# Two attention layers: one pair's output product is held in float32 and projected together with the next pair's

## The chip, the cores and the metric

The kernel runs on the 8 cores of one Trainium2 chip, one image per core, with no communication between cores. The metric is the device time in microseconds of the slowest core; a run's time is the median of several executions.

## The reference

Two attention layers follow each other over images of 512 channels and 32 x 32 = 1024 pixels. The first normalises its input by groups; both add their input back. Per layer, shortened:

```python
xn  = group_norm(x)                      # first layer only
qkv = w_qkv @ xn + b_qkv                 # 512 -> 3 x 512, 8 heads of 64 channels
w   = softmax(q.T @ k * 64 ** -0.5)      # 1024 x 1024 for each head
h   = w @ v                              # per head
out = w_proj @ h + b_proj + x            # first layer: divided by sqrt(2)
```

All values are float32.

## The kernel before

**Numbers.** Products of the projections and of the scores are made from split operands: a float32 value is a rounded part (HI) and its remainder (LO), both in the fast format, and a product is three matmuls (HI HI, HI LO, LO HI). ScalarE rounds (it writes the HI part) and GpSimd subtracts to get the LO part. The attention product (`attend`, "pv") uses float32 probabilities and values directly.

**Tiling.** The 8 heads are worked on as 4 pairs, 0 to 3 ("third pair" is pair 2, "last pair" is pair 3). A layer has 32 steps; step 8 p + b makes the scores of pair p for the 128 pixels of block b, both heads. A pair's pixels fall into four quarters of 256 pixels (two steps each). For a score block VectorE takes the row maximum (L593), ScalarE the exponential with the row sum (L468), VectorE the reciprocal (L598), GpSimd scales (L787), and VectorE transposes within 32 x 32 blocks (L609). When a quarter's four score blocks are transposed, SyncE's queue moves the blocks to their places with sixteen transfers (`shuffle`, L287), which wait until the buffer two quarters back is free (`pt_used`). TensorE takes the product with the values three steps later (L389). The last quarter of the last pair is turned on TensorE instead (L374).

**Order.** Each engine runs a fixed list in program order. On TensorE, a step runs `scores(layer, step + 1)` and then the items of `schedule(layer)` for this step. The three score buffers make the scores wait for an exponential (`exp_done`). The items are:

- q, k and v projections of later pairs, placed by the table `QKV`, the last at step 22. They read `xs`, the layer's input in two parts (HI, LO), 4 channel blocks by 1024 pixels.
- `("pv", p, quarter)` at step 8 p + 2 quarter + 5.
- `("proj", p, quarter, part)` at step 8 p + 2 quarter + 8, part 0 ahead of the other items of the step and part 1 behind them. A part is six matmuls of 256 columns. VectorE then adds its 128 x 512 results to `acc` (`add_projection`, L619). Those of the last pair stand in the lists `END_A`, `END_B` and `END_C` after the last step.

So steps 8 to 14 hold projections of pair 0 and steps 16 to 22 those of pair 1, each at every second step. Steps 24 to 30 hold those of pair 2.

All small products (q, k, v, pv, proj) take turns on two PSUM banks; each waits until its bank's contents have been taken away (`small_free`). After a pv product ScalarE writes `o_hi` (L501) and `o_sum` (L502, float32) in its next step, and GpSimd subtracts to `o_lo` (L803, `rest_o`). `project_out` waits for `o_split` and uses the pair's output weights `wo[pair % 2]`. Weights are loaded, rounded (L533) and split (L797) following the list `WEIGHTS`; the output weights of pairs 0 to 3 are treated at steps 5, 11, 18 and 27.

At a layer's end VectorE and GpSimd write the next layer's `xs` from `acc`.

Of the kernel before, what the change touches and what calls it, by code (L numbers as in the profile page):

```python
# [5 lines left out]
F32 = mybir.dt.float32  # L6
F32R = mybir.dt.float32r
ALU = mybir.AluOpType
# [3 lines left out]
P = 128  # L12
# [18 lines left out]
SHUFFLED = QUARTERS - BY_PE  # L31


QKV = ((0, ("v", 0, 1)), (0, ("v", 0, 2)), (1, ("v", 0, 3)), (2, ("k", 1, 0)), (3, ("k", 1, 1)), (3, ("q", 1, 0)), (4, ("v", 1, 0)), (6, ("v", 1, 1)), (6, ("q", 1, 1)),
       (8, ("k", 2, 0)), (10, ("k", 2, 1)), (12, ("q", 2, 0)), (14, ("v", 1, 2)), (16, ("q", 2, 1)), (18, ("v", 1, 3)), (18, ("k", 3, 0)),
       (20, ("k", 3, 1)), (20, ("q", 3, 0)), (22, ("q", 3, 1)))
# [2 lines left out]
def schedule(layer):  # L39

    items = [[] for _ in range(STEPS)]
    at = {(p, quarter): 8 * p + 2 * quarter for p in range(PAIRS) for quarter in range(4)}
    for (p, quarter), scored in at.items():
        if scored + 8 < STEPS - 1:
            items[scored + 8].append(("proj", p, quarter, 0))
    for step, item in QKV:
        items[step].append(item)
    for (p, quarter), scored in at.items():
        if scored + 8 < STEPS - 1:
            items[scored + 8].append(("proj", p, quarter, 1))  # L50
        if scored + 5 < STEPS - 1:
            items[scored + 5].append(("pv", p, quarter))
    return items
# [39 lines left out]
def build(nc, x, w, pm, y):  # L93
# [9 lines left out]
    with ExitStack() as ctx:  # L103
# [59 lines left out]
        to_act = sem("to_act")  # L163
        to_dve = sem("to_dve")
        o_out = sem("o_out")
        o_split = sem("o_split")
        qk_out = sem("qk_out")
        qk_split = sem("qk_split")
# [46 lines left out]
        def w_tile(kind, pair, part):  # L215

            if kind == "v":
                return wv[:, part, :, pair % 2 * P:(pair % 2 + 1) * P]
            return wo[pair % 2][:, part] if kind == "o" else wt[kind][:, part]

        def head_part(key, part):

# [77 lines left out]
        def _(pe):  # L300
# [92 lines left out]
            def project_out(layer, key):  # L393

                _, p, quarter, part = key
                if quarter == 0 and part == 0:

                    pe.wait_ge(w_ready["o"], 1).then_inc(w_ready["o"], -1)
                if part == 0:
                    pe.wait_ge(o_split, 1).then_inc(o_split, -1)  # L400
                out = start_small(layer, key)
                for i in range(2):
                    for n, (wl, o) in enumerate(((HI, o_hi), (HI, o_lo), (LO, o_hi))):
                        last = nc.tensor.matmul(out[:, i * 256:(i + 1) * 256], wo[p % 2][:, wl, 2 * part + i, :], o[:, quarter % 2, :], start=n == 0, stop=n == 2)  # L404
                last.then_inc(to_dve, 1)

            def group_mean(key):
# [44 lines left out]
        def _(act):  # L452
# [42 lines left out]
            def keep_o(layer, key):  # L495

                _, p, quarter = key
                n = bank[layer, key]
                act.wait_ge(to_act, 1).then_inc(to_act, -1)  # L499
                act.sem_inc(pt_used, 1)  # L500
                nc.scalar.activation(o_hi[:, quarter % 2, :], ps_m[n][:, 0:256], ACT.Identity, bias=bias_at(layer, p, 2))  # L501
                own(nc.scalar.activation(o_sum[:, quarter % 2, :], ps_m[n][:, 0:256], ACT.Identity, bias=bias_at(layer, p, 2)))  # L502
                act.sem_inc(small_free[n], 1)
                act.sem_inc(o_out, 1)

            def keep_turned(layer, u):

# [43 lines left out]
            for layer in range(LAYERS):  # L551
                before = BETWEEN
                for step in range(STEPS):
                    inputs = [key for key in before if key[0] in "qkv"]
                    exps(layer, 2 * step)
                    for key in inputs[:1]:
                        take(layer, key)
                    exps(layer, 2 * step + 1)
                    for key in inputs[1:] + [key for key in before if key[0] == "pv"]:
                        take(layer, key)  # L560
                    for n, kind, pair, at in passes(layer):
                        if at + 1 == step:
                            next_stage(n)
                    for n, kind, pair, at in passes(layer):
                        if at == step:

                            act.wait_ge(stage_ready[n % 2], 16).then_inc(stage_ready[n % 2], -16)
                            round_w(kind, pair, stage[n % 2][:], w_hi)
                    before = steps[layer][step]
# [208 lines left out]
        def _(pool):  # L778
# [21 lines left out]
            def rest_o(quarter):  # L800

                pool.wait_ge(o_out, 1).then_inc(o_out, -1)  # L802
                nc.gpsimd.tensor_tensor(o_lo[:, quarter % 2, :], o_sum[:, quarter % 2, :], o_hi[:, quarter % 2, :].bitcast(F32), ALU.subtract).then_inc(o_split, 1)  # L803

            def rest_qk(layer, key):

                pool.wait_ge(qk_out, 1).then_inc(qk_out, -1)
# [23 lines left out]
            for layer in range(LAYERS):  # L831
                before = []
                for step in range(STEPS):
# [3 lines left out]
                        if key[0] in "qk":  # L837
                            rest_qk(layer, key)
                    for key in before:
                        if key[0] == "pv":  # L840
                            rest_o(key[2])
                    for n, kind, pair, at in passes(layer):
                        if at == step:
                            rest_w(kind, pair, stage[n % 2][:])
                            pool.sem_inc(stage_used[n % 2], 1)
# [52 lines left out]
```

## Time and profile before

| | |
|---|---|
| measured, median of 3 runs | 474.61 us (473.6 to 475.35) |
| span of the profiled execution, slowest core (core 3) | 472.3 us |
| spans of the eight cores | 466.2 to 472.3 us |
| mean granted TensorE clock of core 3 | 0.991 |
| busy: TensorE matmuls, VectorE, ScalarE, GpSimd | 426.6, 367.9, 269.8, 254.7 us |
| moved by DMA | 76.13 MB, mean 161 GB/s |

The profile is of one execution on the slowest core. Its own time is known as the span, from its first to its last instruction; the measured times are of other executions, without the profiler, and the median lies 474.61 - 472.3 = 2.3 us above the span. PE is TensorE, DVE VectorE, ACT ScalarE, POOL GpSimd, SP SyncE; a q behind a name (SPq, PEq) is the engine's sequencer. The two layers take about half of the span each: the first layer's steps begin at about 36 us and its last step ends at about 223 us.

### The profile page before, as it was taken

What the parts mean: (1) busy time and instruction counts of PE and PEld (TensorE: products, weight loads), DVE (VectorE), ACT (ScalarE), POOL (GpSimd) and SP (SyncE); (2) the same over time, 40 slices, a digit from 0 to 9 for tenths busy, and PEclk for the clock granted to TensorE, in tenths of its full rate; (3) what the DMA queues carried; (4) which work ended last, traced back from release to release, by engine and by line L of the source; (5) the groups of instructions that cost most, each with busy time, mean ns of one, the idle gap of its engine ahead of it and who ended that gap; (6) DMA issues with size and microseconds to landing.
All of it is one profiled execution on the core that took longest, in us unless ns stands there. A gap on an engine that the chain in (4) does not pass through costs nothing. (4 is left out here: it accounts for less than half of the span.)

```text
span 472.3 us, 9207 instructions; the slowest of 8 cores (466.2 to 472.3 us)
## 1 busy us (share of the span) xinstructions
PE 426.6 (90%) x3012; PEld 319.3 (68%) x3012; DVE 367.9 (78%) x502; ACT 269.8 (57%) x469; POOL 254.7 (54%) x237
## 2 busy tenths in 40 slices
PE   0489999999999999887999999999999999988895
PEld 0368877766777777555778887777677767655584
DVE  3644779798999779999376577889999787999742
ACT  1554677556656556565335667665665555645554
POOL 1063578566646557665245457856664655555501
PEclk9998999999999999999899999999999999999999
DMA  7300289987897688899600039999888865789863
GB/s 207 106 1 1 62 202 223 230 216 188 190 207 185 155 200 195 200 220 224 145 1 1 1 85 236 219 209 205 199 205 196 187 157 133 178 186 212 191 181 109
DMA packets 30718, 76.13 MB, mean 161 GB/s; under 512 B 8656, under 2 KB 9680, under 8 KB 30672
## 3 DMA queue, kind: packets, MB, share of 16 engines
q1 hardware_dynamic: 26928, 68.73, 61.8%
q10 hardware_dynamic: 3744, 6.82, 5.9%
q8 instruction: 24, 0.39, 0.4%
q14 instruction: 22, 0.18, 0.1%
HBM read 10.51 MB, written 2.10 MB: 27 GB/s over the span
## 5 line engine op out<-in xcount | busy, mean ns | idle before, releaser
L787 POOL TENSOR_SCALAR probs<-probs,row_inv 128x1024 f32<-128x1024 f32 x120 | 134.7, 1125 | 141.3 <-POOLq L786 56.0
L468 ACT ACTIVATE probs<-ps_scores,neg_max 128x1024 f32<-128x1024 f32 x120 | 134.0, 1117 | 96.8 <-ACTq L464 96.7
L593 DVE TENSOR_REDUCE neg_max<-ps_scores 128x1 f32<-128x1024 f32 x128 | 153.7, 1202 | 41.3 <-DVEq L592 41.1
L609 DVE STREAM_TRANSPOSE probs_blocks<-probs 128x1024 f32<-128x1024 f32 x120 | 147.5, 1229 | 3.7 <-POOL probs L787 2.0
L389 PE MATMUL ps_small<-probs_t,v_pixels 128*64 128x256 f32 x1024 | 118.7, 386 | 5.6 <-PEq L304 4.4
L358 PE MATMUL ps_scores<-k_heads,q_heads 64*128 64x512 f32 x768 | 106.3, 408 | 9.3 <-ACT probs L468 6.1
L389 PEld LDWEIGHTS ps_small<-probs_t,v_pixels 128*64 128x64 f32 x1024 | 75.0, 138 | 46.0 <-issue 16.9
L358 PEld LDWEIGHTS ps_scores<-k_heads,q_heads 64*128 64x128 f32 x768 | 67.5, 184 | 38.2 <-issue 12.0
L619 DVE TENSOR_TENSOR acc<-ps_small,acc 128x512 f32<-128x512 f32 x64 | 43.3, 677 | 28.7 <-DVEq L617 28.4
L404 PE MATMUL ps_small<-o_hi,w_o 128*128 128x256 f32 x256 | 59.8, 298 | 5.0 <-PEq L304 4.8
L404 PEld LDWEIGHTS ps_small<-o_hi,w_o 128*128 128x128 f32 x256 | 43.6, 188 | 17.8 <-issue 17.3
L326 PE MATMUL ps_small<-xs,w_k 128*128 128x512 f32 x192 | 49.7, 408 | 5.0 <-DVE xs L693 3.5
L340 PEld LDWEIGHTS ps_small<-w_v,xs 128*128 128x128 f32 x384 | 47.9, 195 | 4.8 <-issue 4.8
L340 PE MATMUL ps_small<-w_v,xs 128*128 128x256 f32 x384 | 50.7, 290 | 0.3
L326 PE MATMUL ps_small<-xs,w_q 128*128 128x512 f32 x192 | 47.1, 394 | 0.4
L326 PEld LDWEIGHTS ps_small<-xs,w_k 128*128 128x128 f32 x192 | 36.1, 194 | 15.5 <-issue 4.8
L326 PEld LDWEIGHTS ps_small<-xs,w_q 128*128 128x128 f32 x192 | 35.2, 188 | 9.1 <-issue 2.1
L803 POOL TENSOR_TENSOR o_lo<-o_sum,o_hi 128x256 fp32r<-128x256 f32 x32 | 23.9, 748 | 23.1 <-POOLq L802 23.1
L404 PE MATMUL ps_small<-o_lo,w_o 128*128 128x256 f32 x128 | 36.0, 281 | 0.0
L404 PEld LDWEIGHTS ps_small<-o_lo,w_o 128*128 128x128 f32 x128 | 24.2, 189 | 0.5
L501 ACT ACTIVATE o_hi<-ps_small,per_partition 128x256 fp32r<-128x256 f32 x32 | 15.0, 467 | 15.4 <-ACTq L499 15.4
L468 ACT ACTIVATION_READ_ACCUMULATOR probs<-ps_scores,neg_max 128x1 f32 x120 | 23.0, 192 | 0.0
(66 smaller groups left out, 294.1 us busy)
## 6 DMA issues: line engine op xcount, KB each, us to landing
probs_t<-probs_blocks SPq DMA_DIRECT2D x480, 128.0 KB, 3.1
w_stage<-w ACTq DMA_DIRECT2D x26, 256.0 KB, 4.5
acc<-x SPq DMA_DIRECT2D x8, 256.0 KB, 6.5
probs_t<-w SPq DMA_DIRECT2D x4, 256.0 KB, 8.6
y<-acc SPq DMA_DIRECT2D x4, 256.0 KB, 2.6
y<-acc SPq DMA_DIRECT2D x8, 128.0 KB, 1.9
w_stage<-w SPq DMA_DIRECT2D x2, 256.0 KB, 8.8
per_partition<-pm SPq DMA_DIRECT2D x1, 20.0 KB, 7.1
```

The source lines that it names most:

```text
L326: last = nc.tensor.matmul(out[:], wt[kind][:, wl, k, :], xs[:, xl, k, halves[half]], start=n == 0, stop=n == len(terms) - 1)
L340: last = nc.tensor.matmul(out[:, i * 256:(i + 1) * 256], xs[:, xl, k, pixels], wv[:, wl, k, :], start=m == 0, stop=m == len(terms) - 1)
L358: last = nc.tensor.matmul(ps_s[(first + h) % SLOTS][:, halves[half]], qs[rows, ql, qb * P:(qb + 1) * P], ks[rows, kl, p % 2, halves[half]] ...
L389: last = nc.tensor.matmul(out[h * D:(h + 1) * D, 0:256], vst[:, p, c, h * D:(h + 1) * D], pt[quarter % 2][:, :, c, h, :].rearrange("p a (b ...
L404: last = nc.tensor.matmul(out[:, i * 256:(i + 1) * 256], wo[p % 2][:, wl, 2 * part + i, :], o[:, quarter % 2, :], start=n == 0, stop=n == 2)
L468: nc.scalar.activation(probs_of(layer, u), ps_s[n % SLOTS][:], ACT.Exp, bias=neg_max[:, u % 2:u % 2 + 1], accum_out=row_sum[:, u % 2:u % 2 ...
L501: nc.scalar.activation(o_hi[:, quarter % 2, :], ps_m[n][:, 0:256], ACT.Identity, bias=bias_at(layer, p, 2))
L593: nc.vector.tensor_reduce(neg_max[:, u % 2:u % 2 + 1], ps_s[(2 * layer * STEPS + u) % SLOTS][:], AX_X, ALU.max, negate=True).then_inc(max_ ...
L609: done = nc.vector.transpose(blocks[g % 3][:, :, :, u % 2, u // 2 % 2, :].rearrange("p t c i -> p c t i"), probs_of(layer, u).rearrange("p ...
L619: add = nc.vector.tensor_tensor(at, ps_m[n][:].rearrange("p (c q) -> p c q", c=2), at, ALU.add)
L787: nc.gpsimd.tensor_scalar(probs_of(layer, u), probs_of(layer, u), row_inv[:, u % 8:u % 8 + 1], 1.0, ALU.mult, ALU.mult).then_inc(probs_rea ...
L803: nc.gpsimd.tensor_tensor(o_lo[:, quarter % 2, :], o_sum[:, quarter % 2, :], o_hi[:, quarter % 2, :].bitcast(F32), ALU.subtract).then_inc( ...
```

## The change

Pair 1 (`HELD`) no longer goes through `o_hi`, `o_sum` and `o_lo`. ScalarE writes its attention product once, in float32, over the values of pair 0 (`vst[:, 0]`), which are no longer read by then. When the last q projection (step 22) has read `xs`, ScalarE rounds all four quarters with one instruction of 128 x 1024 into `xs` (step 23), and GpSimd subtracts one quarter in each of steps 23 to 26. The projections of pair 1 in steps 16 to 22 go away, with their additions; those of pair 2 in steps 24, 26, 28 and 30 have six terms instead of three. Since the output weights of pairs 1 and 2 are then needed together, those of pair 3 go into a part of `xs` too.

```diff
+HELD = 1
+HELD_ROUND, HELD_REST = 23, (23, 24, 25, 26)
...
-        if scored + 8 < STEPS - 1:
+        if p != HELD and scored + 8 < STEPS - 1:
             items[scored + 8].append(("proj", p, quarter, 0))
...
-        if scored + 8 < STEPS - 1:
+        if p != HELD and scored + 8 < STEPS - 1:
             items[scored + 8].append(("proj", p, quarter, 1))
...
+        def wo_part(pair, part):
+            if pair == PAIRS - 1:
+                return xs[:, part, :, HALF:HALF + P]
+            return wo[pair % 2][:, part]
+        def held(part, quarter):
+            return xs[:, part, quarter, 0:256]
+        def held_sum(quarter):
+            return vst[:, 0].rearrange("p c m -> p (c m)")[:, quarter * 256:(quarter + 1) * 256]
...
                 _, p, quarter, part = key
+                both = p == HELD + 1
                 if quarter == 0 and part == 0:
-                    pe.wait_ge(w_ready["o"], 1).then_inc(w_ready["o"], -1)
+                    pairs = 2 if both else 1
+                    pe.wait_ge(w_ready["o"], pairs).then_inc(w_ready["o"], -pairs)
                 if part == 0:
                     pe.wait_ge(o_split, 1).then_inc(o_split, -1)
+                    if both:
+                        pe.wait_ge(held_split, 4 * layer + quarter + 1)
+                terms = [(p, HI, o_hi[:, quarter % 2, :]), (p, HI, o_lo[:, quarter % 2, :]), (p, LO, o_hi[:, quarter % 2, :])]
+                if both:
+                    terms = [(HELD, HI, held(HI, quarter)), (HELD, HI, held(LO, quarter)), (HELD, LO, held(HI, quarter))] + terms
                 out = start_small(layer, key)
                 for i in range(2):
-                    for n, (wl, o) in enumerate(((HI, o_hi), (HI, o_lo), (LO, o_hi))):
-                        last = nc.tensor.matmul(out[:, i * 256:(i + 1) * 256], wo[p % 2][:, wl, 2 * part + i, :], o[:, quarter % 2, :], start=n == 0, stop=n == 2)
+                    for n, (pair, wl, o) in enumerate(terms):
+                        last = nc.tensor.matmul(out[:, i * 256:(i + 1) * 256], wo_part(pair, wl)[:, 2 * part + i, :], o, start=n == 0, stop=n == len(terms) - 1)
...
+                if p == HELD:
+                    own(nc.scalar.activation(held_sum(quarter), ps_m[n][:, 0:256], ACT.Identity, bias=bias_at(layer, p, 2)))
+                    act.sem_inc(small_free[n], 1)
+                    return
...
+            def round_held():
+                nc.scalar.activation(xs[:, HI, :, 0:256], vst[:, 0].rearrange("p (q c) m -> p q (c m)", q=4), ACT.Copy).then_inc(held_out, 1)
...
                     for key in inputs[1:] + [key for key in before if key[0] == "pv"]:
                         take(layer, key)
+                    if step == HELD_ROUND:
+                        round_held()
...
+            def rest_held(layer, quarter):
+                pool.wait_ge(held_out, layer + 1)
+                nc.gpsimd.tensor_tensor(held(LO, quarter), held_sum(quarter), held(HI, quarter).bitcast(F32), ALU.subtract).then_inc(held_split, 1)
...
-                        if key[0] == "pv":
+                        if key[0] == "pv" and key[1] != HELD:
                             rest_o(key[2])
+                    if step in HELD_REST:
+                        rest_held(layer, HELD_REST.index(step))
```

## Rows read from the trace of the kernel before

**Rows 1.** TensorE's busy time over the span (page, part 1).

```profile
PE 426.6 (90%) x3012; PEld 319.3 (68%) x3012; DVE 367.9 (78%) x502; ACT 269.8 (57%) x469; POOL 254.7 (54%) x237
```

**Rows 2.** Windows, the first layer: length, busy by engine, clock, DMA share, GB/s.

```profile
161.25:175.59 14.34, 14.28 (x94) 10.27 (x92) 10.79 (x15) 8.61 (x15) 8.90 (x9) 1.00 0.75 182
...
187.00:197.24 10.24, 8.76 (x70) 5.84 (x68) 9.95 (x15) 6.60 (x12) 7.03 (x8) 1.00 0.86 197
197.24:208.11 10.87, 8.76 (x68) 6.41 (x68) 10.87 (x15) 6.07 (x11) 6.83 (x8) 1.00 1.03 216
...
225.34:230.60 5.26, 5.26 (x33) 3.29 (x34) 0.00 (x0) 0.00 (x0) 1.06 (x1) 0.69 0.91 212
```

**Rows 3.** TensorE's timeline, steps 2 to 6, the first layer: start, length (us), work.

```profile
54.71 1.66 PE L358 MATMUL ps_scores<-k_heads,q_heads 64*128 64x512 f32 x12
...
59.24 1.66 PE L358 MATMUL ps_scores<-k_heads,q_heads 64*128 64x512 f32 x12
...
66.49 1.66 PE L358 MATMUL ps_scores<-k_heads,q_heads 64*128 64x512 f32 x12
...
76.33 1.65 PE L358 MATMUL ps_scores<-k_heads,q_heads 64*128 64x512 f32 x12
...
83.72 1.66 PE L358 MATMUL ps_scores<-k_heads,q_heads 64*128 64x512 f32 x12
```

**Rows 4.** TensorE's timeline, steps 18, 20 and 22 of the first layer.

```profile
146.94 1.65 PE L358 MATMUL ps_scores<-k_heads,q_heads 64*128 64x512 f32 x12
...
155.26 0.28 PE L404 MATMUL ps_small<-o_hi,w_o 128*128 128x256 f32 x1
...
156.06 1.65 PE L358 MATMUL ps_scores<-k_heads,q_heads 64*128 64x512 f32 x12
...
161.25 1.65 PE L358 MATMUL ps_scores<-k_heads,q_heads 64*128 64x512 f32 x12
...
170.41 1.65 PE L358 MATMUL ps_scores<-k_heads,q_heads 64*128 64x512 f32 x12
...
175.59 1.65 PE L358 MATMUL ps_scores<-k_heads,q_heads 64*128 64x512 f32 x12
...
181.81 1.65 PE L358 MATMUL ps_scores<-k_heads,q_heads 64*128 64x512 f32 x12
```

**Rows 5.** TensorE's timeline, step 20 of the second layer.

```profile
383.45 1.65 PE L358 MATMUL ps_scores<-k_heads,q_heads 64*128 64x512 f32 x12
...
392.57 1.65 PE L358 MATMUL ps_scores<-k_heads,q_heads 64*128 64x512 f32 x12
```

**Rows 6.** VectorE's timeline, two row maxima of the first layer's last pair.

```profile
196.99 1.20 DVE L593 TENSOR_REDUCE neg_max<-ps_scores 128x1 f32<-128x1024 f32 x1
...
199.31 1.19 DVE L593 TENSOR_REDUCE neg_max<-ps_scores 128x1 f32<-128x1024 f32 x1
```

**Rows 7.** Page, part 5: shapes, count, busy us, mean ns, idle before.

```profile
L619 DVE TENSOR_TENSOR acc<-ps_small,acc 128x512 f32<-128x512 f32 x64 | 43.3, 677 | 28.7 <-DVEq L617 28.4
...
L803 POOL TENSOR_TENSOR o_lo<-o_sum,o_hi 128x256 fp32r<-128x256 f32 x32 | 23.9, 748 | 23.1 <-POOLq L802 23.1
```

**Rows 8.** ScalarE's rounding of one weight tile, grouped by shape.

```profile
L533 ACT ACTIVATE w_o<-w_stage 128x512 fp32r<-128x512 f32 x8 | 5.0, 622 | 0.7 <-ACTq L567 0.7
```

**Rows 9.** TensorE's timeline, last pair of the first layer; idle before in brackets.

```profile
202.38 1.66 PE L358 MATMUL ps_scores<-k_heads,q_heads 64*128 64x512 f32 x12 [0.94 <-ACT probs L468]
...
225.34 5.27 PE L389 MATMUL ps_small<-probs_t,v_pixels 128*64 128x256 f32 x32 [2.76 <-PEq L304]
```

**Rows 10.** TensorE's timeline, the same product in the second layer.

```profile
445.38 3.67 PE L389 MATMUL ps_small<-probs_t,v_pixels 128*64 128x256 f32 x32 [0.84 <-PEq L304]
```

**Rows 11.** SyncE's sixteen issues of one quarter: ns min/median/max, first, last.

```profile
L287 SPq DMA_DIRECT2D probs_t<-probs_blocks x16: 507/578/1431, 177.2 to 187.3; - x16
```

**Rows 12.** The same view for the quarter two later.

```profile
L287 SPq DMA_DIRECT2D probs_t<-probs_blocks x16: 507/577/1309, 199.5 to 209.5; - x16
```

**Rows 13.** GpSimd's timeline, step 23 of the first layer.

```profile
186.34 1.28 POOL L808 TENSOR_TENSOR q_heads<-qk_sum,q_heads 128x512 fp32r<-128x512 f32 x1
```

More of the change, by code:

```diff
@@ L165, in build @@
         o_out = sem("o_out")
+        held_out = sem("held_out")
+        held_split = sem("held_split")
         o_split = sem("o_split")
@@ L218, in w_tile @@
                 return wv[:, part, :, pair % 2 * P:(pair % 2 + 1) * P]
-            return wo[pair % 2][:, part] if kind == "o" else wt[kind][:, part]
+            if kind == "o":
+                return wo_part(pair, part)
+            return wt[kind][:, part]
+        def wo_part(pair, part):
[6 more added lines that the diff above has]
+            return vst[:, 0].rearrange("p c m -> p (c m)")[:, quarter * 256:(quarter + 1) * 256]
         def head_part(key, part):
```

## The prediction

> **What bounds the kernel now.** I first read the busy times. TensorE is busy 90% of the span [rows 1], which is an average, so I then cut the attention steps of one layer into windows. They show two regimes. In steps 19 and 20 TensorE fills 14.28 of 14.34 us, while VectorE has 3.5 us to spare. In the last pair's steps it is the other way round: in the window of 10.87 us TensorE is busy 8.76 and VectorE all 10.87, and the transfer engines are full too (share 1.03) [rows 2]. The same matmuls are therefore dear in one place and nearly free in the other. I took TensorE's timeline for the exact price, then the waits and the queue of the transfers for what comes late next.
>
> **1. TensorE's work that leaves steps 16, 18, 20 and 22.** I call a step the stretch from one pair of scores to the next: twelve score matmuls and the items of that step. Before the change, step 18 takes 156.06 - 146.94 = 9.12 us, step 20 takes 9.16 and step 22 takes 6.22 [rows 4]. Step 16 holds the same work as step 22 (two parts of a projection and one q half), so I give it 6.22 as well. The trace also has steps without a projection. Scores and one k half take 4.53 us, scores with a k and a q half 7.25, scores with a v part and a q half 7.39 [rows 3]. These are what the four steps become (k and q halves are both twelve matmuls of 512 columns). The gains are 1.69, 1.73, 1.91 and 1.69, which is 7.02 us. In the second layer step 20 takes 9.12 [rows 5], so its gain is 0.04 less there. Sum for two layers: **-14.0 us**, if TensorE alone set these steps.
>
> **2. VectorE's floor.** One score block costs VectorE 2.32 us from one row maximum to the next [rows 6], so a step costs 4.64 without additions. The change also takes eight additions of 0.68 us per layer [rows 7] out of these steps, and with them the waits on late projections, so VectorE falls to this floor. Steps 16 and 22 would take TensorE 4.53, hence 0.11 us is lost twice per layer: **+0.4**. The pv steps between them take 175.59 - 170.41 = 5.18 us [rows 4], above the floor. That the additions go is worth nothing beyond this: in the steps where VectorE sets the time, the third pair had its own additions and keeps just as many.
>
> **3. The matmuls that arrive in steps 24, 26, 28 and 30.** The last six matmuls of a projection take 156.06 - 155.26 = 0.80 us [rows 4]; twelve more per step cost at most 1.6. They lie in TensorE's idle time. A window of two steps has 10.24 - 8.76 = 1.5 or 10.87 - 8.76 = 2.1 us of it [rows 2], half of it a wait of 0.94 for ScalarE's exponential of the scores [rows 9]. The price is 0; without that cover it would be 1.6 x 8 = 12.8. In step 30 they lie in the wait ahead of the attention product of the last pair's second quarter: 2.76 us in the first layer [rows 9], 0.84 in the second [rows 10]. In the second layer this leaves up to 1.6 - 0.8 = 0.8 us, which runs beside the next term and does not add to it.
>
> **4. SyncE's queue, which is late next.** Each quarter of transposed probabilities is sixteen transfers of 128 KB. The third pair's first quarter was issued from 177.2 to 187.3 us, and the last issue takes about 0.58 [rows 11], so SyncE is held for 10.7 us. Until now the next quarter was ready 11.4 us later (the lengths 5.18 + 6.22 of two steps). After the change it is ready 4.53 + 5.18 = 9.7 us later, and must wait 10.7 - 9.7 = 1.0. SyncE needs 209.5 - 199.5 + 0.58 = 10.6 us per quarter in the following steps [rows 12], which last 10.2 to 10.9 [rows 2]; it catches up little. I let 0.7 us of the lag reach the last product in each layer, where TensorE stands waiting already: **+1.4**. Bounds: at the minimum issue time of 0.507 us sixteen issues take 8.1 and there is no lag (0); if the whole lag stays and full transfer engines stretch each of the next quarters by another 0.2 to 0.4, it is 1.6 to 2.4 per layer.
>
> Here a rule on bandwidth would give another sum. The trace has the engines full at 216 GB/s [rows 2]. The Trainium skill (DMA: Bandwidth & Descriptors, "Where 436 GB/s comes from") puts the fabric's ceiling at about 435 GB/s and says it is this side that limits copies inside SBUF. By that figure the transfers would have half their capacity free and term 4 would be 0, for 461.0 us. The trace disagrees at 216 with a share of 1.03, so I keep the term.
>
> **5. Edits at nothing.** ScalarE loses four roundings of 256 columns per layer and gains one of 1024. Rounding 512 columns takes 0.62 us [rows 8], so the long one is between 0.62 and 1.24; I take 1.1. Behind it in step 23 stand the next weight load and the exponential of step 24, which TensorE needs only after a pv product (5.18 - 1.6 = 3.6 us). It costs what exceeds about 2 us of ScalarE's free time, so 0, at most 0.6 per layer. GpSimd's subtractions (0.75 us each [rows 7]) are the same number, moved to steps 23 to 26. The first stands behind the remainder of the last q half, which ends at 186.34 + 1.28 = 187.6 [rows 13]; it ends at 188.4. The projection that waits for it starts 1.6 us after the scores of step 24. I find those by adding the pv step to the start of the last scores in rows 4: 181.81 + 5.18 + 1.6 = 188.6. So there are 0.2 us to spare and then about 1 us of TensorE's idle time; the price is 0. If a rest comes later than that, the projection waits, and with it the next scores, VectorE's maximum and the exponential. The other three have a whole step more. The third pair's two weight waits become one, and its last output weight lands in another place by the same copies: no instruction more. No DMA is added or moved.
>
> **Sum.** -14.0 + 0.4 + 1.4 = -12.2. The profiled execution has a span of 472.3 us; the median of the runs shown is 474.6, so 2.3 us lie outside the span and do not change. 474.6 - 12.2 = **462.4 us**, a span of about 460.1.
>
> **The rivals.**
> (a) The clock returns. After the wait of 2.76 us TensorE was granted 0.69 of its clock over 5.26 us [rows 2], and the product took 5.27 us instead of 3.67 [rows 9, 10]: 1.6 us at the lower level of 1.2 GHz. With 1.6 us more work ahead, this wait shrinks to about 1.2 plus the lag. For it: after 0.84 us the clock was not lowered [rows 10]. Against: nothing here lies between. It gives 462.4 - 1.6 = 460.8. The Trainium skill's clock gate (TensorE: Matmul & The Clock Gate, Part 1) says the clock falls after idleness and comes back under load; the two rows agree.
> (b) Transfers bind the last pair more than I reckon. The share is 1.03 there already, and what comes sooner must share it. At 2.4 us per layer in place of 0.7 it is 462.4 + 3.4 = 465.8. Against: steps 19 to 20 have a share of only 0.75.
> (c) Slower: GpSimd's rests hold TensorE. The place is the first part of each combined projection, eight in all. The price is what each rest is late beyond its 0.2 us and the 0.9 of TensorE's idle time. At 3.2 us late each, 8 x 2.1 = 16.8, or 479.2 us. It decides when they are 2.7 us late, because 8 x 1.6 eats up the gain. Against: GpSimd's queue is 8.90 of 14.34 us busy before and 7.03 of 10.24 after [rows 2].
> (d) The gain is not there, because VectorE or the queue of ScalarE already sets steps 16 to 22 as well. Against: VectorE is busy 10.79 of 14.34 us there and ScalarE 8.61 [rows 2]. If only steps 18 and 20 gain, it is 474.6 - 7.2 + 1.4 = 468.8.
>
> **How the numbers follow.** Forecast 0.55, (a) 0.20, (b) 0.12, (c) 0.04, (d) 0.06; 0.03 for no change at all. The range runs from (a) with half of term 4 gone, 460.0, to a little beyond (b), 466.5. Within 0.5%, or 2.4 us, a measurement of this kernel hardly tells a change. Only the last 0.03 and part of (c) fall there: faster 0.92, same 0.04, slower 0.04.
>
> **What would show it.** Steps 16 to 22 have TensorE nearly without a gap, at 4.5 to 4.7, 7.3 and 7.3 us for the steps with projections before. VectorE has 48 additions instead of 64. SyncE's first issue of the third pair's second quarter comes about 1 us after its last transpose. The combined projection starts right behind the scores; a wait there for GpSimd means (c). The last pair's pairs of steps still take 10.2 to 10.9 us; 11 or more means (b) or that the matmuls were not hidden. A granted clock of 1.0 in the first layer's last products means (a). I am wrong if the last pair's steps grow by more than 1.5 us per layer.

## The result and the profile after

The changed kernel takes 462.8 us against 474.2 us for the kernel before, medians on the same chip. The ratio is 0.974 with a 95% interval of 0.971 to 0.978, that is 2.6% faster. The forecast was 462.4 us in a range of 460.0 to 466.5. Later, on other occasions, the same pair gave ratios of 0.972 (0.968 to 0.975) and 0.973 (0.970 to 0.975), with 459.9 and 460.6 against 473.0 and 472.9 us. In some executions one die runs at a lower granted clock and takes about 45 us longer (508.5 us in one of the four of the changed kernel); the medians hold them, the ratios leave them out.

The page of after, core 6 with a span of 461.1 us, shows first what was to change and what was not. TensorE has as many instructions as in [rows 1]. VectorE's additions are 48 instead of the 64 of [rows 7], and 24 of GpSimd's subtractions are left on the old line.

```profile
PE 423.5 (92%) x3012; PEld 318.3 (69%) x3012; DVE 358.1 (78%) x486; ACT 269.4 (58%) x463; POOL 254.8 (55%) x237
...
L659 DVE TENSOR_TENSOR acc<-ps_small,acc 128x512 f32<-128x512 f32 x48 | 32.4, 676 | 15.0 <-DVEq L657 14.5
...
L843 POOL TENSOR_TENSOR o_lo<-o_sum,o_hi 128x256 fp32r<-128x256 f32 x24 | 18.1, 753 | 21.0 <-POOLq L842 21.0
```

TensorE's timeline of after, steps 18 to 22 of the first layer, answers to [rows 4]:

```profile
145.34 1.66 PE L381 MATMUL ps_scores<-k_heads,q_heads 64*128 64x512 f32 x12
...
152.74 1.66 PE L381 MATMUL ps_scores<-k_heads,q_heads 64*128 64x512 f32 x12
...
157.93 1.66 PE L381 MATMUL ps_scores<-k_heads,q_heads 64*128 64x512 f32 x12
...
165.19 1.66 PE L381 MATMUL ps_scores<-k_heads,q_heads 64*128 64x512 f32 x12
...
170.38 1.67 PE L381 MATMUL ps_scores<-k_heads,q_heads 64*128 64x512 f32 x12
...
174.94 1.66 PE L381 MATMUL ps_scores<-k_heads,q_heads 64*128 64x512 f32 x12
```

Step 18 takes 152.74 - 145.34 = 7.40 us (forecast 7.39), step 20 takes 7.26 (7.25) and step 22 takes 4.56 (4.53). The second layer, as in [rows 5], agrees with 7.27:

```profile
373.94 1.67 PE L381 MATMUL ps_scores<-k_heads,q_heads 64*128 64x512 f32 x12
...
381.21 1.66 PE L381 MATMUL ps_scores<-k_heads,q_heads 64*128 64x512 f32 x12
```

The windows of after answer to [rows 2]. The first is steps 20 and 21 (the prediction calls this window steps 19 and 20, which changes none of its numbers), then steps 24 and 25, 26 and 27, 28 and 29, and the attention product of the last pair's second quarter.

```profile
157.93:170.38 12.45, 12.45 (x82) 8.73 (x80) 9.61 (x13) 8.22 (x14) 8.23 (x8) 1.00 0.89 217
180.14:190.85 10.71, 9.99 (x83) 7.70 (x82) 10.71 (x15) 6.71 (x12) 8.80 (x10) 1.00 0.87 198
190.85:205.84 14.99, 11.67 (x82) 8.84 (x80) 12.27 (x17) 7.28 (x13) 9.76 (x10) 0.89 1.01 233
205.84:216.09 10.25, 9.95 (x84) 7.23 (x82) 8.44 (x12) 4.45 (x8) 4.07 (x4) 1.00 1.00 222
220.94:224.60 3.66, 3.66 (x34) 2.27 (x34) 1.21 (x4) 1.21 (x2) 2.75 (x3) 1.00 0.76 176
```

In steps 24 and 25 TensorE is now busy 9.99 of 10.71 us and VectorE still all of it: the added matmuls fill idle time. Two steps later the window is 14.99 us long instead of the 10.87 of the same two steps before. Its cause is the first of the next two rows, the attention products that answer to [rows 9] (idle time before in brackets):

```profile
200.55 5.36 PE L412 MATMUL ps_small<-probs_t,v_pixels 128*64 128x256 f32 x32 [3.19 <-issue]
...
220.94 3.67 PE L412 MATMUL ps_small<-probs_t,v_pixels 128*64 128x256 f32 x32
```

The wait for transfers has changed its place. It was 2.76 us ahead of the last pair's second quarter, whose product then had a granted clock of 0.69. Now it is 3.19 us ahead of the third pair's last quarter, and this product takes 5.36 us. Its granted clock is 0.68, so for most of it TensorE is at the lower of its two levels:

```profile
200.55:205.84 5.29, 5.29 (x32) 3.62 (x32) 3.04 (x4) 2.05 (x4) 3.25 (x3) 0.68 1.02 230
```

The later product, the second row above, has no wait.

These are SyncE's sixteen issues for the third pair's last quarter and those for the last pair's first. They answer to [rows 11, 12], whose quarters are the third pair's third and the last pair's first; the prediction numbers them wrongly as the third pair's first and so on, which changes none of its times.

```profile
L310 SPq DMA_DIRECT2D probs_t<-probs_blocks x16: 507/592/1511, 182.6 to 193.9; - x16
...
DMA to landing us min/median/max: 2.7/5.1/6.6
```

```profile
L310 SPq DMA_DIRECT2D probs_t<-probs_blocks x16: 519/592/1562, 194.6 to 205.4; - x16
```

The blocks of the last pair's first quarter were ready when this transpose of VectorE ended, at 191.32 + 1.22 = 192.5 us, and its first transfer was issued at 194.6, 2.1 us late:

```profile
191.32 1.22 DVE L649 STREAM_TRANSPOSE probs_blocks<-probs 128x1024 f32<-128x1024 f32 x1
```

The wait of 3.19 us belongs to the quarter ahead of this one. Its blocks were ready at 182.0, so it was issued 0.7 us late, and its slowest transfer took 6.6 us from issue to landing. On core 1, whose TensorE does not wait there, the same quarter was ready at 179.8:

```profile
L310 SPq DMA_DIRECT2D probs_t<-probs_blocks x16: 507/582/1444, 180.1 to 190.4; - x16
...
DMA to landing us min/median/max: 2.3/3.8/4.2
```

Core 6 is 1.3 us behind core 1 in the issues (0.3 at the first and 1.0 more by the last) and 2.4 in the landing. So the larger part of the wait is slow transfers, the smaller part late issues.

The waits differ from core to core, so I put the stretches of all eight cores side by side. They are cut at the starts of TensorE's scores and of the last pair's second product, and given as means over the cores in us, from the profile of each kernel. "After" is the second profile of the changed kernel, on the chip of the experiments.

| stretch | before | after | difference |
|---|---|---|---|
| steps 15 to 22, both layers | 102.97 | 89.14 | -13.83 |
| steps 23 to 28, first layer (least to most) | 31.04 (30.9 to 31.8) | 32.19 (31.7 to 35.3) | +1.15 |
| steps 23 to 28, second layer | 30.55 | 30.77 | +0.22 |
| from there to the last pair's second product, both layers | 21.55 | 22.37 | +0.82 |
| start to step 15; from that product to step 15 of the next layer | 255.37 | 254.47 | -0.90 |
| from the second layer's product to the end | 27.04 | 26.96 | -0.08 |
| span | 468.54 | 455.90 | -12.64 |

The first row is the same within 0.1 us on every core and in both layers (44.6 instead of 51.5 each). What is given back sits in the last pair's steps. The 0.9 gained elsewhere is mostly the clock: three cores of before ran the product at the end of the first layer in 5.3 us, none of after does. The table holds one profiled execution each. The other two profiles of the changed kernel agree in the rows of steps 15 to 22 and of the second layer's steps 23 to 28; the first layer's steps 23 to 28 have means of 33.1 and 32.6 us there, so what is given back is 2.2 to 2.9 us.

### The profile page after: what moved, and what is told of

Its sections match the earlier page's. It is cut to its first block and busy times, and to the rows that moved or that the text cites. A ratio compares the mean times of both kernels' runs of the same rounds, so it can differ in the third digit from the quotient of the medians.

```text
span 461.1 us, 9127 instructions; the slowest of 8 cores (453.0 to 461.1 us)
## 1 busy us (share of the span) xinstructions
PE 423.5 (92%) x3012; PEld 318.3 (69%) x3012; DVE 358.1 (78%) x486; ACT 269.4 (58%) x463; POOL 254.8 (55%) x237
## 5 line engine op out<-in xcount | busy, mean ns | idle before, releaser
L381 PEld LDWEIGHTS ps_scores<-k_heads,q_heads 64*128 64x128 f32 x768 | 67.4, 184 | 34.7 <-issue 12.2
L659 DVE TENSOR_TENSOR acc<-ps_small,acc 128x512 f32<-128x512 f32 x48 | 32.4, 676 | 15.0 <-DVEq L657 14.5
L434 PE MATMUL ps_small<-o_hi,w_o 128*128 128x256 f32 x128 | 31.7, 290 | 0.4 <-PEq L327 0.3
L843 POOL TENSOR_TENSOR o_lo<-o_sum,o_hi 128x256 fp32r<-128x256 f32 x24 | 18.1, 753 | 21.0 <-POOLq L842 21.0
L434 PEld LDWEIGHTS ps_small<-o_hi,w_o 128*128 128x128 f32 x128 | 23.1, 189 | 4.5 <-issue 4.4
L512 ACT ACTIVATE qk_sum<-ps_small,per_partition 128x512 f32<-128x512 f32 x32 | 21.8, 681 | 1.7 <-POOL k_heads L853 1.7
L853 POOL TENSOR_TENSOR q_heads<-qk_sum,q_heads 128x512 fp32r<-128x512 f32 x16 | 20.6, 1285 | 3.0 <-POOLq L852 3.0
L853 POOL TENSOR_TENSOR k_heads<-qk_sum,k_heads 128x512 fp32r<-128x512 f32 x16 | 20.7, 1291 | 1.8 <-POOLq L852 1.8
```

The costliest lines, as they stand in the source:

```text
L381: last = nc.tensor.matmul(ps_s[(first + h) % SLOTS][:, halves[half]], qs[rows, ql, qb * P:(qb + 1) * P], ks[rows, kl, p % 2, halves[half]] ...
L434: last = nc.tensor.matmul(out[:, i * 256:(i + 1) * 256], wo_part(pair, wl)[:, 2 * part + i, :], o, start=n == 0, stop=n == len(terms) - 1)
L512: own(nc.scalar.activation(qk_sum[:, at % 2, :], ps_m[n][:], ACT.Identity, bias=bias_at(layer, pair, "qk".index(kind)), scale=SCALE if kin ...
L659: add = nc.vector.tensor_tensor(at, ps_m[n][:].rearrange("p (c q) -> p c q", c=2), at, ALU.add)
L853: nc.gpsimd.tensor_tensor(head_part(key, LO), qk_sum[:, place[layer, key] % 2, :], head_part(key, HI).bitcast(F32), ALU.subtract).then_inc ...
```

## The experiments

Times are medians; ratios are to the kernel before, on the same chip.

**The changed kernel again, and what arrives in the last pair.** The first kernel is the changed one; the second leaves the held pair's terms out of the combined projections.

```diff
-                if both:
-                    terms = [(HELD, HI, held(HI, quarter)), (HELD, HI, held(LO, quarter)), (HELD, LO, held(HI, quarter))] + terms
```

> The changed kernel unaltered, as the measure for the other kernels on this chip. It should take 462.8 us again, 11.5 less than before. In every core's trace, steps 15 to 22 (from the scores of block 16 to those of block 24) should take 44.6 us per layer instead of 51.5. If the wait for the transfers is a matter of chance between cores, other cores than core 6 will show it ahead of the third pair's last product.

> The changed kernel without the three terms of the held pair in the combined projections: their 96 matmuls per layer (twelve in each of eight parts is cut to six) are left out, and with them pair 1's share of the output. All else stays, the held product and its split too. If the arriving matmuls lie in TensorE's idle time, as I reckoned, this is at most 1.6 us faster than the changed kernel (0.8 per layer, in the last step before the wait for the transfers): 461 to 463 us. If they are paid for, it is faster by up to 11 us (8 steps of 1.4): near 452.

Measured: 459.9 us, 0.972 (0.968 to 0.975), and 460.7 us, 0.974 (0.969 to 0.978). Leaving 96 matmuls out (forty-eight per layer) gains nothing. On the mean of the cores the second layer's steps 23 to 28 take 30.59 instead of 30.77 us, and the way from there to the last pair's second product 10.71 instead of 11.04. The first layer's steps 23 to 28 take 31.7 on an undisturbed core in both. The arriving matmuls are hidden but for these 0.5 us, in the idle time of [rows 2, 9]. Of the 0.5, the 0.2 of steps 23 to 28 is the same on every core; the 0.3 behind them is less than the cores differ among themselves (10.5 to 11.9 us). Without the arriving matmuls the slow product is back at the end of the first layer: four of the eight cores take 5.0 to 6.3 us for it instead of 3.67, where none of the changed kernel does. So the added work also keeps the clock up, and part of what it costs is paid back by that. Other cores than before showed the 35 us, here core 4.

**What the departing part was worth.** Two kernels change the kernel before, each in pair 1 alone. One cuts the terms of the projection, the other the additions.

```diff
-                    for n, (wl, o) in enumerate(((HI, o_hi), (HI, o_lo), (LO, o_hi))):
+                    terms = ((HI, o_hi), (HI, o_lo), (LO, o_hi))[:1 if p == 1 else 3]
+                    for n, (wl, o) in enumerate(terms):
```

> The kernel before, with pair 1's projections in steps 16 to 22 cut from three terms to one (the two terms with a LO part are left out); its additions, waits and places stay. 32 matmuls of 0.12 us per layer go. If TensorE alone sets these steps, they shrink by 3.8 us per layer, and since the third pair's quarters then follow faster, SyncE's lag gives back up to 1 per layer: 467 to 469 us against 474.2. If the additions and the waits of VectorE are the cause of the gain, it stays within 1 us of 474.2.

```diff
-                at = acc[:, 2 * part:2 * part + 2, quarter_cols(quarter)]
+                cols = slice(quarter * 256, quarter * 256 + (8 if p == 1 else 256))
+                at = acc[:, 2 * part:2 * part + 2, cols]
```

> The kernel before, with pair 1's eight additions per layer cut from 512 to 16 columns (the rest of pair 1's share is left out of the output); its matmuls stay. VectorE loses about 0.55 us eight times per layer. If TensorE sets steps 16 to 22, nothing is gained: 473.5 to 474.5 us. If VectorE's additions are part of the bound, it is up to 8.8 us faster.

Measured: 469.5 us, 0.992 (0.990 to 0.995), and 471.8 us, 0.997 (0.994 to 1.000). Both expectations were half right. With a third of the matmuls left, steps 15 to 22 go from 51.5 to 49.6 us per layer: 1.9 and not 3.8. With small additions they go to 50.9: 0.6, where TensorE alone would have given nothing. TensorE's timeline of the first kernel shows what is left, with the idle time before in brackets:

```profile
146.10 1.67 PE L358 MATMUL ps_scores<-k_heads,q_heads 64*128 64x512 f32 x12
...
147.70 0.50 PE L405 MATMUL ps_small<-o_hi,w_o 128*128 128x256 f32 x2
148.71 3.10 PE L340 MATMUL ps_small<-w_v,xs 128*128 128x256 f32 x24 [0.51 <-PEq L304]
...
154.72 1.66 PE L358 MATMUL ps_scores<-k_heads,q_heads 64*128 64x512 f32 x12
```

ScalarE's timeline of the same kernel shows what it waits for:

```profile
147.62 0.47 ACT L502 ACTIVATE o_hi<-ps_small,per_partition 128x256 fp32r<-128x256 f32 x1
147.98 0.47 ACT L503 ACTIVATE o_sum<-ps_small,per_partition 128x256 f32<-128x256 f32 x1
```

Two matmuls of part 0 end, and the v product waits 0.51 us for its PSUM bank. There are two banks, used in turn. The bank that the v product gets is that of the last attention product, and ScalarE empties it with two copies until 147.98 + 0.47 = 148.45 us. In the kernel before, the six matmuls of part 0 filled just this time. So the projection cost TensorE time and also turns of the banks, and taking it away entirely was worth more than its matmuls. The changed kernel shows how much more. There the v product of step 18 has no part 0 ahead of it:

```profile
146.93 3.12 PE L363 MATMUL ps_small<-w_v,xs 128*128 128x256 f32 x24
```

With one term left the step takes 154.72 - 146.10 = 8.62 us, without the projection 7.40. Of these 1.22 us, 1.02 lie ahead of the v product: it starts 2.61 us after the scores instead of 146.93 - 145.34 = 1.59. The two matmuls of part 0 are 0.24 of that; the rest is the wait for the bank. No run changed the matmuls and the additions together, so how their effects add up is not shown.

**Both parts behind.** To test the banks, part 0 was put behind the other items too, still with one term.

```diff
-        if scored + 8 < STEPS - 1:
-            items[scored + 8].append(("proj", p, quarter, 0))     # ahead of the q, k, v items
+        if p != 1 and scored + 8 < STEPS - 1:
+            items[scored + 8].append(("proj", p, quarter, 0))
...
+        if p == 1 and scored + 8 < STEPS - 1:
+            items[scored + 8].append(("proj", p, quarter, 0))     # behind them
```

> The kernel before, with pair 1's projections cut to one term as in one_term, and part 0 of each set behind the q, k or v items of its step instead of ahead of them. In one_term the four steps with projections shrank by 0.47 us each and not by 0.95, and TensorE stood idle 0.51 us after part 0 for the PSUM bank that ScalarE was still emptying. If this turn of the banks is the second half of the price of a projection, the wait of 0.5 us vanishes and steps 15 to 22 shrink by up to 2 us more per layer: 465 to 467 us against 469.5 for one_term. If VectorE, whose addition of part 0 now waits longer, sets the time instead, it stays at 469 or is slower.

Measured: 499.1 us, 1.054 (1.048 to 1.059), far slower than either theory said. TensorE's timeline of this kernel:

```profile
154.18 0.40 PE L407 MATMUL ps_small<-o_hi,w_o 128*128 128x256 f32 x2
159.28 0.68 PE L407 MATMUL ps_small<-o_hi,w_o 128*128 128x256 f32 x2 [4.71 <-PEq L306]
159.89 2.93 PE L360 MATMUL ps_scores<-k_heads,q_heads 64*128 64x512 f32 x12
```

The wait of 0.5 us is gone, but between part 0 and part 1 stands one of 4.71 us, and the scores behind it take 2.93 us instead of 1.65, at a granted clock of 0.50, the lower level. Part 1 now gets the bank of the k or q product just ahead of part 0. ScalarE empties that bank only behind the second exponential of the step; this one needs VectorE's second maximum, which stands in VectorE's list behind the addition of part 0. The timelines of VectorE and ScalarE show this chain: the addition of part 0, the exponential behind the maximum, and the second copy out of the k product's bank, which ends at 158.34 + 0.69 = 159.03 us.

```profile
154.72 0.69 DVE L622 TENSOR_TENSOR acc<-ps_small,acc 128x512 f32<-128x512 f32 x1 [3.61 <-DVEq L620]
...
156.67 1.11 ACT L471 ACTIVATE probs<-ps_scores,neg_max 128x1024 f32<-128x1024 f32 x1 [4.35 <-ACTq L467]
...
158.34 0.69 ACT L485 ACTIVATE qk_sum<-ps_small,per_partition 128x512 f32<-128x512 f32 x1
```

The turn of the banks is therefore a bound in its own right, but in this place it costs more than it gave. No run removed the wait of 0.5 us alone.

**Issues or bytes.** The changed kernel with half of each transfer:

```diff
-                        sp.dma_start(pt[g % 2][to * QUAD:(to + 1) * QUAD, a].rearrange("p c h i -> p (c h i)"),
-                                     blocks[g % 3][a * QUAD:(a + 1) * QUAD, to].rearrange("p c h b i -> p (c h b i)")).then_inc(landed[g % 2], 16)
+                        sp.dma_start(pt[g % 2][to * QUAD:(to + 1) * QUAD, a, 0:4].rearrange("p c h i -> p (c h i)"),
+                                     blocks[g % 3][a * QUAD:(a + 1) * QUAD, to, 0:4].rearrange("p c h b i -> p (c h b i)")).then_inc(landed[g % 2], 16)
```

> The changed kernel with the same number of transfers of transposed probabilities, each moving half of its bytes (the other half of each block is left out; those places are cleared once at the start). If SyncE's issuing makes the quarters late, the issues of a quarter still take about 10 us, the lag of the third pair's quarters stays at about 1 us and the steps 23 to 28 of the first layer stay at 31.7. If the transfer engines' load does it, the lag falls, and the waits of TensorE ahead of the products in steps 25, 27 and at the end (up to 3.2 us on single cores) vanish: slowest core 2 to 4 us shorter, 456 to 458 us.

and with the next layer's weight loads cut short:

```diff
+                width = 32 if n < len(WEIGHTS) and g >= PAIRS else C
-                queue.dma_start(stage[n % 2][:].rearrange("p k m -> p (k m)"), w[g, :, KINDS.index(kind), :]).then_inc(stage_ready[n % 2], 16)
+                queue.dma_start(stage[n % 2][:].rearrange("p k m -> p (k m)")[:, 0:width], w[g, :, KINDS.index(kind), 0:width]).then_inc(stage_ready[n % 2], 16)
```

> The changed kernel with the loads of the next layer's four weight tiles (steps 20 to 25 of the first layer) cut to a sixteenth of their bytes; the second layer then multiplies by leftovers. If the transfer engines are overloaded in the last pair's steps of the first layer, where some cores take 35.3 to 35.7 us instead of 31.7 for steps 23 to 28, those cores vanish and the slowest core is 1 to 4 us shorter. If SyncE's issuing is the cause, nothing changes.

Measured: 458.0 us, 0.968 (0.962 to 0.974), and 459.8 us, 0.972 (0.969 to 0.975). The windows of the half-size kernel show the transfer engines at half load, and yet the issues take as long as ever (median 575 ns; 592 in the changed kernel):

```profile
186.00:196.00 10.00, 9.55 (x78) 6.85 (x78) 9.77 (x14) 6.18 (x11) 8.49 (x9) 1.00 0.52 129
196.00:206.00 10.00, 9.48 (x78) 6.85 (x74) 10.00 (x14) 5.62 (x10) 6.36 (x7) 1.00 0.47 125
206.00:216.00 10.00, 9.60 (x78) 6.91 (x78) 9.84 (x15) 5.77 (x11) 4.71 (x5) 1.00 0.50 130
```

```profile
L310 SPq DMA_DIRECT2D probs_t<-probs_blocks x80: 507/575/2372, 168.9 to 222.8; - x80
...
DMA to landing us min/median/max: 1.9/2.0/4.1
```

From issue to landing a transfer takes 2.0 us at the median, where core 6 of the changed kernel had 4.2 in the same steps.

No core shows the 35 us any more (31.7 to 32.4), and the eight spans lie within 452.3 to 455.0 us instead of 454.2 to 458.8. This profile alone would be weak: six of 24 cores in three profiles of the changed kernel show the 35 us, and `rests_spread` below shows none either, with transfers of full size. But over all executions that the ratio counts the mean span of a core is 454.2 us against 455.7 and 456.1 for the changed kernel, and the slowest core is at 455.6 on average against 458.1 and 458.4. (These are different chips; the kernel before differs by 0.7 us at most between them.) So the bytes cost the changed kernel 1.5 to 2 us on a core and some 2.6 on the slowest. The kernel before was not run with half the bytes, so how much of this the change itself added is not known. The 31.7 itself stays, with transfers half as large: it is neither bytes nor landing.

The kernel with short weight loads shows less than was meant. Core 2 still had its 36.0 us, and the time is unchanged. But the loads that it cuts are issued ahead of the late quarter, the last of them at 174.7 us. Two whole loads are still issued in steps 25 and 26, beside that quarter's transfers:

```profile
185.11 0.35 ACTq L261 DMA_DIRECT2D w_stage<-w  x1
...
191.29 0.33 ACTq L261 DMA_DIRECT2D w_stage<-w  x1
```

So the loads up to step 23 are not what overloads; of the two that are left this run says nothing.

**The held product's own instructions.** Without the long rounding, the four subtractions and their wait:

```diff
-                    if step == HELD_ROUND:
-                        round_held()
...
-                    if both:
-                        pe.wait_ge(held_split, 4 * layer + quarter + 1)
...
-                    if step in HELD_REST:
-                        rest_held(layer, HELD_REST.index(step))
```

> The changed kernel without ScalarE's long rounding and without GpSimd's four subtractions of the held product per layer, nor the wait for them; the combined projection multiplies what lies in x. I costed both edits at nothing, so it should take what the changed kernel takes, within 1 us. If GpSimd's rests hold TensorE (my rival c) or the long rounding delays the exponential, it is faster by what they cost, up to 0.6 per layer for the rounding.

Measured: 460.4 us, 0.974 (0.970 to 0.978), no different in the whole. But the first layer's steps 23 to 28 take 31.1 us on four of its cores instead of 31.7, the 0.6 that half the bytes did not touch (the other four take 31.8 to 35.3); in the second layer nothing changes. GpSimd's and VectorE's timelines, core 7 of the changed kernel:

```profile
188.55 1.12 POOL L827 TENSOR_SCALAR probs<-probs,row_inv 128x1024 f32<-128x1024 f32 x1 [0.48 <-POOLq L826]
189.63 0.73 POOL L848 TENSOR_TENSOR xs<-v_pixels,xs 128x256 fp32r<-128x256 f32 x1
190.33 1.30 POOL L837 TENSOR_TENSOR w_q<-w_stage,w_q 128x512 fp32r<-128x512 f32 x1
192.08 2.37 POOL L827 TENSOR_SCALAR probs<-probs,row_inv 128x1024 f32<-128x1024 f32 x2 [0.46 <-POOLq L826]
```

```profile
193.31 1.25 DVE L649 STREAM_TRANSPOSE probs_blocks<-probs 128x1024 f32<-128x1024 f32 x1 [0.18 <-POOL probs L827]
```

and of the kernel without these instructions:

```profile
189.62 1.29 POOL L833 TENSOR_TENSOR w_q<-w_stage,w_q 128x512 fp32r<-128x512 f32 x1
191.37 1.12 POOL L823 TENSOR_SCALAR probs<-probs,row_inv 128x1024 f32<-128x1024 f32 x1 [0.46 <-POOLq L822]
```

```profile
193.01 1.23 DVE L645 STREAM_TRANSPOSE probs_blocks<-probs 128x1024 f32<-128x1024 f32 x1
```

The subtraction at 189.63 pushes that of a weight tile, and this one pushes the scaling of the next score block from 191.37 to 192.08 us. VectorE's transpose waits 0.18 us for it and starts 0.30 later. VectorE has no reserve in these steps, so all that follows is later. ScalarE's long rounding is not the cause of this: it takes 1.05 us and the exponential behind it starts 0.62 us later than without it, but the next one already starts at the same time (180.13 and 180.12 us). These rows explain 0.3 of the 0.6. The other 0.3 appears in step 28 (5.32 us on this core, and 5.05 without these instructions), where TensorE waits for an exponential; its cause is not shown.

**Two attempts to win it back.** The first spreads the subtractions. The second moves the late weights (and the rounding and splitting of one of them behind the last step).

```diff
-HELD_ROUND, HELD_REST = 23, (23, 24, 25, 26)
+HELD_ROUND, HELD_REST = 23, (23, 24, 26, 28)
```

```diff
-           ... ("v", 4, 20), ("v", 5, 22), ("k", 4, 24), ("q", 4, 25), ("o", 3, 27)]
+           ... ("o", 3, 26), ("v", 4, 27), ("v", 5, 28), ("k", 4, 31), ("q", 4, 32)]
```

> The changed kernel unaltered once more, as the measure for the two kernels beside it: 460 to 463 us, with steps 23 to 28 of the first layer at 31.7 us on an undisturbed core.

> The changed kernel with GpSimd's four subtractions of the held product in steps 23, 24, 26 and 28 instead of 23 to 26. Without these subtractions the first layer's steps 23 to 28 took 31.1 us instead of 31.7, and VectorE's transpose in step 26 waited for GpSimd, which in step 25 had a subtraction for a weight tile besides. If that collision is the cause, most of the 0.6 us comes back in the first layer (31.1 to 31.4) and nothing changes in the second, where no such weight tiles are split: 0.3 to 0.6 us faster than the changed kernel. If it is ScalarE's long rounding, nothing comes back.

> The changed kernel with the weights that are treated last moved: the third output tile at step 26 instead of 27, the next layer's v tiles at 27 and 28 instead of 20 and 22, its k and q tiles during and after the last step instead of 24 and 25. No weight is loaded in steps 21 to 26 and GpSimd has no weight to split in steps 20 to 25. If GpSimd's collision and the load on the transfer engines are what the change gives back in the first layer, steps 23 to 28 take 31.0 to 31.2 us on most cores and fewer cores show the 35 us; 0.5 to 2.5 us faster than the changed kernel, 458 to 461. Against it: the products at the layer's end may wait for the weight loads now in steps 27 to 31, and then it is no faster.

Measured, in this order: 460.6 us, 0.973 (0.970 to 0.975); 459.8 us, 0.973 (0.970 to 0.977); 462.3 us, 0.977 (0.974 to 0.979). Spreading brings the first layer's steps 23 to 28 to 31.4 us on all eight cores, the half of the 0.6 that the rows explain (on cores 1 and 4, where no transfer is late, step 28 stays at 5.3 us, against 5.05 on core 7 without the held product's instructions), and leaves the second layer as it was; the kernel's time does not tell it from the changed kernel. The collision on GpSimd is real, and too small to be measured in the total. The later weights are no help: steps 23 to 28 take 31.6 us on all cores, with no weight load in steps 21 to 26, but the way from there to the last pair's second product takes 13.3 us on average instead of 11.0. The reason is on TensorE's timeline of core 1, in the rest of the wait:

```profile
218.48 5.32 PE L412 MATMUL ps_small<-probs_t,v_pixels 128*64 128x256 f32 x32 [3.98 <-issue]
```

It waits 3.98 us for the transfers, which now share the engines with the weights of steps 27 to 29. Moving load within a full stretch moves the wait.

## Why the prediction was right, and where not

**Term 1 (-14.0) was right in size.** With term 2 it forecast -13.6, and the table has -13.8. All three kinds of steps came out within 0.03 us. The reason given, that these are TensorE's matmuls, was incomplete. Two thirds of them alone were worth 1.9 us per layer; only with the last third, and the bank turns that go with it, come the full 6.9. The additions alone were worth 0.6 in the kernel before, where term 2 says that their going is worth nothing beyond the floor. The sum came out because it was made from whole steps without a projection [rows 3], in which the two bank turns of a projection are missing as well, and not from matmul durations: 48 x 0.12 = 5.8 us would have been 1.1 short of the 6.9 measured per layer.

**Term 2 (+0.4) was mis-sized.** Step 22 took 4.56 us, not 4.64. VectorE's floor did not show in a single short step between longer ones, and the term is about 0.1.

**Term 3 (0) was right.** Taking the matmuls out again gave nothing in the time. What they cost is 0.5 us in the second layer, where I had allowed up to 0.8 beside term 4.

**Term 4 (+1.4) was right in its place, but too small, and it was not one cause.** The lag of SyncE's queue appeared. At the third pair's last quarter, where I had 1.0 us, it was 0.7 on core 6 and 2.1 a quarter later; in the second layer it was 1.1 to 2.1 us over the cores, against 0.4 in the kernel before. It hardly lengthened steps 23 to 28: without the held product's own instructions they took 31.1 us on undisturbed cores against 30.9 before. How much of the 0.4 us per layer ahead of the last pair's second product is SyncE's issuing, no run separates; with half the bytes and the same lag this stretch is 0.7 us shorter than in the changed kernel, on the mean of both layers. A large part came from what rival (b) named, the load on the transfer engines: one to three of eight cores waited over 3 us and then took 5.3 to 5.4 us for a product, and with half the bytes none did. How much of this load the change itself added is not shown: the control, half the bytes in the kernel before, was not run. The windows of after reach 233 GB/s at a share of 1.01, those of before 216 at 1.03 [rows 2]. The ceiling of about 435 GB/s that the Trainium skill gives (DMA: Bandwidth & Descriptors, "Where 436 GB/s comes from") is again not met. All that is given back is 2.2 us on the mean of the cores (up to 2.9 in the other profiles), against 1.4 forecast, and it fell within the bounds that term 4 carried into the range.

**Step 5 missed one edit.** I had asked of GpSimd's subtractions only whether the projection would wait for them. It did not; rival (c) did not happen. What stood behind them in the same queue was the scaling of the next score block, and VectorE waited for that: 0.3 us in the first layer, and another 0.3 that comes with the held product's instructions in a way that no run shows.

**Rival (a) came true in part.** The slow product at the end of the first layer was gone on all eight cores, and the mean gained 0.6 us by it. `no_arrival`, with four slow products again, shows that the arriving work is what keeps the clock up, as this rival had it. On the cores with late transfers the slow product came back two quarters earlier, and in each of the three profiles the slowest core is one of these.

The errors have both signs (0.2 more in terms 1 and 2 and 1.0 gained by the clock and elsewhere, against 0.8 more given back), which is why the mean of the cores came within 0.5 us of -12.2. That the time itself did, 462.8 against 462.4, is in part luck: the kernel before measured 474.2 beside it, not the 474.6 that I started from, so the difference was 11.4. In the two later measurements it was 12.4 and 13.1. The profiled executions have three, two and one late cores in this order. What makes a core late is open, and the forecast of 12.2 lies within these differences.

## What to carry to other kernels

Price a moved piece by comparing whole steps with and without it in the same trace. Its own durations leave out the turns of buffers that it takes. Work moved from where its engine sets the time to where another one does gains nearly its whole price, as long as nothing else in the new place is full; here GpSimd's queue and the transfers were nearly so. For each instruction that is moved in an in-order queue, look at the next one behind it and not only at who needs its result.

## What was not expected of the hardware

Sixteen issues take SyncE about 10 us whether a transfer has 128 or 64 KB: the median issue was 592 and 575 ns. A wait of 3.19 us on TensorE was followed by a product of 5.36 us instead of 3.67, so TensorE lost 4.9 us by it, and steps 23 to 28 of that core took 3.9 us longer than on an undisturbed one (35.6 and 31.7 us). Half the size brought the time from issue to landing from 4.2 to 2.0 us at the median. The core that shows it changes from run to run (cores 2, 3 and 6, then core 4, then 6 and 7).
